# The barriers between the stages of a four-part graph network: GpSimd's drain left out, semaphores alone kept

**Trace summary.** One profiled execution on the slowest core, in us unless ns is written; L12 is line 12 of the kernel. 1 busy time (PEld: TensorE's weight loads), 2 busy tenths in 40 slices (PEclk: granted clock), 3 DMA queues, 4 the chain that ended last, 5 costly groups with the idle time before them and its releaser, 6 DMA issues. The chain is left out here.

```text
span 3371.0 us, 43562 instructions
## 1 busy us (share of the span) xinstructions
PE 2414.2 (72%) x12333; PEld 1764.7 (52%) x12333; DVE 1869.8 (55%) x4323; ACT 1218.8 (36%) x2988; POOL 2145.1 (64%) x1938
## 2 busy tenths in 40 slices
PE   1647995666666377999466666644686999997787
PEld 1435663555555245666355555522574666664676
DVE  6743443555556267444355555534435888886444
ACT  0114442222223273444122222335444555554444
POOL 4556885777777767888577777865404777775100
PEclk9965555788888687555587787767797999998798
DMA  9998998889987556999788988747554666663653
GB/s 296 260 351 312 389 386 276 245 261 270 269 266 215 127 103 201 387 388 361 225 257 251 271 266 255 197 87 140 141 192 126 194 193 194 193 195 104 222 190 124
DMA packets 679422, 790.51 MB, mean 235 GB/s; under 512 B 141399, under 2 KB 563102, under 8 KB 651434
## 3 DMA queue, kind: packets, MB, share of 16 engines
q1 hardware_dynamic: 321380, 498.68, 43.7%
q0 software_dynamic: 118784, 156.95, 19.9%
q10 hardware_dynamic: 239062, 132.59, 13.2%
HBM read 379.46 MB, written 408.59 MB: 234 GB/s over the span
## 5 line engine op out<-in xcount | busy, mean ns | idle before, releaser
L1746 POOL DMA_INDIRECT att_rows<-table,kvrow x784 | 797.1, 1017 | 291.7 <-issue 232.8
L1515 POOL DMA_INDIRECT matrix<-count,place x392 | 619.0, 1579 | 128.8 <-issue 119.4
L2339 POOL DMA_INDIRECT msg_rows<-rows,msg_src x392 | 384.1, 980 | 260.9 <-DMA msg_src<-in_src_pt 141.8
L1596 DVE COPY tab_part<-tab_bank 128x512 f32<-128x512 f32 x400 | 257.3, 686 | 316.8 <-DMA table<-tab_part 277.7
L1803 PE MATMUL att_po<-att_message,att_mate 128*128 128x264 f32 (+1 forms) x1568 | 397.2, 408 | 11.8 <-ACT att_out L1871 5.5
L1637 PE MATMUL tab_bank<-wk,tab_kv 32*128 32x256 f32 x1600 | 364.3, 695 | 35.3 <-DVE tab_part L1596 23.5
L1929 DVE TENSOR_TENSOR att_prod<-att_rows,att_pq 128x512 f32<-128x512 f32 x196 | 134.5, 686 | 425.5 <-DMA att_rows<-table,kvrow 425.3
L1772 PE MATMUL att_pq<-a,att_mate 128*128 128x128 f32 x1152 | 207.1, 337 | 215.3 <-DVE att_prod L1929 215.3
L1803 PEld LDWEIGHTS att_po<-att_message,att_mate 128*128 128x128 f32 x1568 | 304.9, 236 | 69.2 <-DVE att_message L1980 26.7
L1621 ACT ACTIVATE tab_part<-tab_bank 128x512 f32<-128x512 f32 x400 | 221.6, 594 | 322.6 <-DMA table<-tab_part 301.6
L1637 PE MATMUL tab_bank<-wv,tab_kv 32*128 32x256 f32 x1600 | 332.5, 616 | 0.0
(11 more groups left out here) (435 smaller groups left out, 4513.6 us busy)
## 6 DMA issues: line engine op xcount, KB each, us to landing
table<-tab_part SPq DMA_DIRECT2D x200, 1024.0 KB
att_sums<-att_out ACTq DMA_DIRECT2D x196, 272.0 KB
gcn_cells<-matrix SPq DMA_DIRECT2D x50, 800.0 KB
a<-query_rows SPq DMA_DIRECT2D x144, 256.0 KB
query_rows<-a SPq DMA_DIRECT2D x16, 1568.0 KB
att_message<-in_ea_rows SPq DMA_DIRECT2D x98, 256.0 KB, 4.1
sums<-att_out ACTq DMA_DIRECT2D x98, 256.0 KB, 5.5
msg_hidden<-hidden SPq DMA_DIRECT2D x196, 128.0 KB
```

Source lines behind the costliest of these rows:

```text
L1515: nc.gpsimd.indirect_dma_start(D.matrix, bass.IndirectOffsetOnAxis(ap=K.place[:, col:col + 1], axis=0), K.count[:, col:col + 1], None, com ...
L1596: nc.vector.tensor_copy(quad_columns(c // 2, c % 2), bank[c // 2 % 2 * 4 + c % 2][:, :].rearrange("p (n r d) -> p n r d", n=2, d=QUAD)).th ...
L1746: nc.gpsimd.indirect_dma_start(rows[g % RR][:, j, :], None, D.table, bass.IndirectOffsetOnAxis(ap=K.kvrow[:, t:t + 1], axis=0)).then_inc(r ...
L2339: nc.gpsimd.indirect_dma_start(rows[g % RR][:, j, :], None, D.rows, bass.IndirectOffsetOnAxis(ap=src[:, t:t + 1], axis=0)).then_inc(rows_i ...
```

**Old kernel.**

- median of 3 runs: 3377.68 us
- lowest, highest: 3374.59, 3382.0 us
- span of the profiled execution: 3371.0 us (the profile gives no other time for it)
- busy PE / DVE / ACT / POOL: 72% / 55% / 36% / 64%
- POOL: gathers of attention rows (L1746): 784, 797.1 us busy
- POOL: additions to the matrix (L1515): 392, 619.0 us busy

**Task.**

```python
edge_index = jnp.stack([src, dst])
x = _layernorm(x + L0(x, node_type, edge_type, src, dst, ...))   # graph transformer, 2 layers
x = _layernorm(x + L1(x, edge_index, edge_attr_128, ...))        # sums over edges, then a two-layer MLP
x = _layernorm(x + L2(x, edge_attr_4, edge_attr_8, ...))         # weighted messages, sums by receiver
x = _layernorm(x + L3(x, edge_index, ...))                       # 2 graph convolutions with batch norm

def gt_layer(x, ...):                  # one layer of L0
    kT = einsum('nhd,htdo->nhto', typed_linear(x, ntype, Wk), Watt)
    vT = einsum('nhd,htdo->nhto', typed_linear(x, ntype, Wv), Wmsg)
    a = einsum('ehd,ehd->eh', kT[src, :, etype], q[dst]) * pri[:, etype].T / SQRT_D
    att = edge_softmax(a, dst, n)
    hag = segment_sum(vT[src, :, etype] * att, dst, n)
    h = silu(typed_linear(hag, ntype, Wa))
    ...
```

**Modification.** The barrier behind the clearing of a stage's semaphores is made of semaphores alone too, and so is the one behind the second layer, where two clearings become one. The 17 Blocks, the 17 clearings and the 18 barriers behind clearings stay; no transfer and no arithmetic changes.

```diff
     def block(self):
-        return self.stack.enter_context(self.nc.Block())
+        return self.stack.enter_context(self.nc.Block(no_gpsimd_drain=True))
@@
         self.stack.close()
         if exc[0] is None:
             self.nc.clear_and_free_semaphores(self.sems)
-            self.nc.all_engine_barrier()
+            self.nc.all_engine_barrier(sem_only=True)
         return False
@@
                 update(nc, K, D, l, hx, l == LAYERS - 1, w, COUNTS[f"upd{l}"])
-            nc.clear_and_free_semaphores([K.weights])
-            nc.clear_and_free_semaphores([K.cleared, K.wiped, K.chunked])
-            nc.all_engine_barrier()
+            nc.clear_and_free_semaphores([K.weights, K.cleared, K.wiped, K.chunked])
+            nc.all_engine_barrier(sem_only=True)
```

**Outcome.** The kernel now needs 0.68% less time.

The kernel after took 3356.66 us (median of four runs, 3350.43 to 3359.32) against 3377.41 us before (also four runs); the ratio is 0.9932 with a 95% interval of 0.9914 to 0.9951. That is 20.8 us less, by the interval 16.5 to 29.0; forecast were 22.8.

The account below looks back on a forecast made before the run. At a stage boundary the engine reaching the closing barrier last bounds the kernel, with no next-stage work overlapping. Exposed drains 20.96 + barriers 1.8 = 22.8 us; 3377.7 - 22.8 = 3355 us, range 3346 to 3372.

Parts of the forecast that it names:

- only four of the 17 stage ends matter: Closing barriers: GpSimd's drain ends last only in both tab and both att stages; in 13 stages another engine arrives later.
- The drains on the path: GpSimd's line 75 drains ending both tab and both att stages lie wholly on the path: 20.96 us.
- The second barrier: Barrier behind the clearing: its 40 ns GpSimd drain, other engines' drains and merged clearing save 0.1 us each, about 1.8 us.
- The strongest way to the other side: Line 77 clearing's drain or next stage's first indirect DMA inherits 4 to 6 us: about 3376 us; within 0.2%, chance 0.20.
- What follows shifts as it is: Work behind each stage boundary keeps its length, since each stage starts its loads behind the barrier.
- A later guess of mine: Blocks alone changed: line 78 drains take over 4 to 6 us at tab and att ends; 3376 to 3415 us, not faster.

**Why the prediction was right.**

**The place.** I said that only four of the 17 stage ends matter, because in the others another engine arrives at the closing barrier after GpSimd's drain has ended. This held with one exception: at the end of the second projection stage GpSimd's drain ended last too, at 1330.4 us against 1329.3 for ScalarE. There GpSimd's program ends without a wait for its last gathers, so most of the drain's 19.3 us, from 1311.1 us on, lay over them (the last ended at 1326.2 us); 1.1 us stood on the path, 0.2 to 1.1 us in the five traces that keep this drain, and the forecast had nothing for it. The main cause of the faster time is GpSimd's drain at the close of the two table stages and the two attention stages: 4.38, 5.94, 4.38 and 6.26 us in which all engines stood. With the change in these four alone the kernel took 3356.5 us, as with the whole change (3356.7); with the change everywhere else it took 3379.8 us against 3375.9 before, a ratio of 1.0014 (0.9998 to 1.0029). Of the twelve drains that another engine outlasted seven took 4.9 to 26.7 us, and no cost of theirs shows in the times.

**The size.** The drains on the path were counted with their full length, 20.96 us. The trace gives 20.9 us for the same four places: from the end of GpSimd's program to the release of the barrier it took 21.7 us in all before and 0.8 after. Measured were 20.8 us for the whole, with an interval of 16.5 to 29.0 us: the size is borne out to some microseconds, and the agreement to a tenth is luck. The full length counts because GpSimd had by then waited for its own transfers and the last of the other engines had arrived 8 to 15 us earlier, so nothing else had to be waited for in that time. The Trainium skill, "Perfetto Trace Analysis", section "DMA Instruction — SWDGE (GPSIMD)", says that the recorded end of a GpSimd DMA is when its descriptors are written, not when its data has landed. The rows agree in kind: the last store of the first attention stage ended at 1136.9 us in the record, and GpSimd's program, which waits for it, ended at 1138.2. The drain began only after that, so it was not the landing of these stores that it stood for.

**The second barrier.** I estimated 0.1 us for each of 18 barriers, 1.8 us, from drains of 40 ns. With only these barriers changed the ratio was 0.9997 (0.9979 to 1.0014): nothing that the times can show. The traces show that this term was too large. From the end of the last engine's drain at the closing barrier to GpSimd's first event at the second barrier it took 0.69 us before (median of the twelve stages where another engine comes last), 0.62 with the second barriers alone changed, 0.75 with the Blocks alone changed and 0.68 with both. What a second barrier of semaphores alone saves, some 0.07 us, a closing barrier of semaphores alone takes back: it lets go 0.09 to 0.11 us after the last engine's drain, in place of 0.02 to 0.03. So in the whole change this term is about nothing.

**The strongest way to the other side.** I feared that the clearing's own drain would inherit the cost once the long one was gone, or that the next stage's first indirect DMA would. Neither happened: the clearing's drains took 66 to 154 ns after and 65 to 167 before; the first gather of attention started 0.8 us behind the second barrier in both kernels (568.65 behind 567.8, and 563.73 behind 562.9) and took 1.05 us in both. A later guess of mine, that the drain of the second barrier would take it over if that were kept, fell too: with the Blocks alone changed it stayed at 40 to 55 ns and the kernel took 0.9953 of the time before (0.9937 to 0.997). So the drain of the second barrier and the one at a Block's close are not the same, although the trace calls both DRAIN; what sets them apart is not shown.

**What was left out.** "What follows shifts as it is" was not quite so. The stage of messages took 533.5, 540.0 and 536.0 us in the three traces in which the stages other than the table and attention stages ended without the drain, and 531.4 to 532.9 in the five in which they ended with it. Some microseconds of the gain may be given back there. It was seen in the traces alone and not tried by itself; in the times it does not show, as the kernel with only the four stages changed, which keeps those drains, took 3356.5 us and the whole change 3356.7.

**What to carry to other kernels.**

A drain at a barrier costs at most what lies between its end and the later of two moments: the end of all other work of its engine, and the arrival of the last of the other engines. So list for each stage end who arrives last before counting drains: here 4 of 17 counted in full, a fifth with 1.1 us, and the longest of all not at all. Where an engine arrives last and has already waited by semaphores for all that it has sent, a drain behind these waits adds its whole length; here it could be left out. Count, too, what the barrier in its place costs: here some 0.07 us at each stage end. When the drain goes, look at the next instruction of its kind on that engine, which might inherit the time.

**What the runs showed of the hardware.**

GpSimd's drain at the close of a Block lasts 4.4 to 6.3 us even where GpSimd has waited for all its indirect transfers, and its length belongs to the stage: 4381 ns in both tab stages, 5937 and 6263 in the two att stages, within 6 ns of that in every trace that has them. In stages without an indirect transfer it took 34 to 41 ns when no other work of GpSimd was unfinished. What it does in those microseconds no run shows.

In the stage of messages GpSimd's 392 gathers ran slower in the traces where the drains ahead of that stage were gone. The view by line gives busy time, mean ns of one and the idle time before; first the kernel before, then the one with tab and att alone changed:

```profile
L2339 POOL DMA_INDIRECT msg_rows<-rows,msg_src x392 | 384.1, 980 | 260.9 <-DMA msg_src<-in_src_pt 141.8 <-issue 119.1
```

```profile
L2339 POOL DMA_INDIRECT msg_rows<-rows,msg_src x392 | 384.3, 980 | 258.9 <-DMA msg_src<-in_src_pt 139.7 <-issue 119.2
```

and the kernel after, and the one with all but the four changed:

```profile
L2339 POOL DMA_INDIRECT msg_rows<-rows,msg_src x392 | 395.1, 1008 | 259.7 <-DMA msg_src<-in_src_pt 140.5 <-issue 109.4 <-DVE msg_sc L2441 6.4
```

```profile
L2339 POOL DMA_INDIRECT msg_rows<-rows,msg_src x392 | 389.0, 992 | 258.7 <-DMA msg_src<-in_src_pt 139.5 <-issue 115.8 <-ACT msg_sc L2396 1.8
```

All five traces with those drains have 384.0 to 384.4 us of these gathers, the three without have 389.0, 390.4 and 395.1. In the timelines two or three slow gathers, 4 to 6 us apart, stand about 30 us behind the first in all eight traces; in six of them they are three, of 1.1 to 1.6, 1.4 and 1.6 us in place of 0.94. Without the drains groups of three, of about 1.4, 1.4 and 1.6 us, come again and again: with the Blocks alone changed they begin 54, 218 and 383 us behind the first gather, with all but the four changed 110, 275 and 439 us, and in the kernel after 53 and 218 us. Each of these groups begins 127 gathers behind the one before, and single slow ones follow. Which of the drains ahead matters, and why, stays open.
